# Half A of a four-block attention kernel: four rows in flight, and float32 value products in quarters of the columns

## The chip, the cores and the metric

One core of a Trainium2 chip. The metric is the device time of one execution in microseconds (us); less is better. The engines are TensorE (PE in the rows, its weight loads PEld), VectorE (DVE), ScalarE (ACT), GpSimd (POOL) and SyncE (SP, which here only issues DMA). Each walks its own list of instructions in order; semaphores join them.

## The reference

A batch of 8 rows of 128 tokens, 256 features each, goes through four blocks, in float32:

```
h  = rms_norm(x) * w ;  q,k,v = where(vm, h @ v_qkv, h @ l_qkv)      # vm: which expert a token has
x += where(vm, ctx @ v_dense, ctx @ l_dense)                         # ctx: causal attention, 16 heads of 16, rotary
x += cross_attention(rms_norm(x), ctx_1024) @ cdense_w               # 16 heads of 8
x += where(vm, mlp_v(rms_norm(x)), mlp_l(rms_norm(x)))               # silu(gate) * up @ down, 688 wide
x  = memory_block(x, ctx_1024)                                       # attention of one head, a gate with a bias, a norm
x += tanh(g1) * attention(layernorm(x), ctx_1024) @ Wo               # "media": 16 heads of 64, masked
x += tanh(g2) * gelu(layernorm(x) @ W1) @ W2
x  = memory_block(x, ctx_1024)
```

A softmax row is exp(s - max) divided by its sum, and the output is that times the values.

## The kernel before, in words

**Three stages.** Half A does the self attention and the cross attention of each of the 8 rows. At its end a row's normalised tokens are scattered to DRAM, sorted by expert (`sorted_x`, a DMA that GpSimd issues, line 581). The tile stage runs the gated MLP over 9 sorted tiles of 128 tokens, each with the weights of one expert. Half B gathers a row back (`back`) and does the memory block m0, media attention, the feed-forward part and the memory block m1.

**Slots and order.** A row works in one of three slots (`SLOTS = 3`, class `Slot`), a set of SBUF buffers; row r + 3 takes the slot of row r, so at most three rows are in flight. Each half is a list of named steps (`HALF_A`, `TILE`, `HALF_B`). In what order the steps of all rows stand in each engine's list is written out in the string `ORDER`: a sign says which engine takes the next step of which row (digits TensorE, capitals ScalarE, small letters VectorE). GpSimd walks VectorE's list. The eight banks of PSUM are handed out along the same order: a step that fills a bank waits until its earlier content is drained.

**Attention in half A** (`attention`, for each engine). The 16 heads go in 4 units of 4. A unit's steps before the change:

- S: TensorE computes the scores of 4 heads into one bank (self in pairs of units), VectorE takes the negated maxima (L834), ScalarE does four exponentials (L642) into `pr`, which has room for two units.
- T: TensorE transposes the four heads (`turn`, L1083). ScalarE casts the result to float16 (`pT_hi`, L633), VectorE subtracts that from it (`pT_lo`, L853): a probability is the sum of two float16 numbers.
- V: TensorE multiplies, for each head, the two parts as the stationary operand with the values (L1169). The values stand as three bf16 parts side by side, and a column of ones beside them gives the softmax's sum.
- N: VectorE adds the three parts (L862), takes the reciprocal of the sum (L865) and scales (L873) into `on_a`.

After the four units `oT` (self) or `coT` (cross) turns `on_a` back with transposes, ScalarE evacuates, and `dense` or `cdense` follows. The splitting of the values into parts is done by ScalarE (L611) and VectorE (L1004 to L1006 for self, L968 to L971 for cross, where L968 belongs to the keys).

Media attention in half B works otherwise, in float32: the exponentials also deliver their sums (`accum_out`, for each an ACTIVATION_READ_ACCUMULATOR), VectorE takes the reciprocal (step R, L839), GpSimd scales `pr` (L572), TensorE transposes, VectorE copies (L848), and the values are the stationary operand, 64 columns wide, two heads beside each other in the array (L1159).

**Loads.** SP issues nearly all loads, in the order of its program (`get`, L422). `w_down` and `norm_w` come at the start. W_mem and W_gate of the memory blocks are loaded once the last row's `encT` is filled, Wkv and Wq right behind, as their places come free. Then SP waits for all scatters and loads the first tiles (L481); each tile's result goes to `sorted_y` (L497). Before the last of these stores SP issues the 3 MB of Wo, W1 and W2.

**The gates' bias** is split into three bf16 parts by VectorE in row 0's `cdense` step (`bias_parts`, L821 to L826) and added by a product with ones (in L1092).

Of the kernel before, what the change touches and what calls it, by code (L numbers as in the profile page):

```python
# [37 lines left out]
LAGS = {"S": 0, "T": 1, "V": 2, "N": 3}  # L39
SLOTS = 3  # L40
PAIRED = ("self",)

POOL_SETUP, DVE_SETUP, SMALL = 6 + 3 * 2 * SLOTS, 16, 4
# [30 lines left out]
def attention_steps(a):  # L74
    def stage(s, n):
        if s == "S" and a in PAIRED:
            return step(f"{a}.S{n}", [f"{a}.score.{n + k}" for k in range(2) if n % 2 == 0], [f"{a}.score.{n}"])
        if s == "S":
            return step(f"{a}.S{n}", [f"{a}.score.{n}"])
        if s == "T":  # L80
            return step(f"{a}.T{n}", [f"{a}.pT.{n}"])
        if s == "V":
            return step(f"{a}.V{n}", [f"{a}.pv.{n}"], [])
        return step(f"{a}.N{n}", [], [f"{a}.pv.{n}"])
    return [stage(s, n - lag) for n in range(UNITS + LAGS["N"]) for s, lag in LAGS.items() if 0 <= n - lag < UNITS]


def media_steps():


    of = {"S": lambda n: ([f"media.score.{n + k}" for k in range(2) if n % 2 == 0], [f"media.score.{n}"]),
          "R": lambda n: ([], []),
          "T": lambda n: ([f"media.pT.{n}"], [f"media.pT.{n}"]),
          "V": lambda p: ([f"media.pv.{p}"], [f"media.pv.{p}"])}
    return [step(f"media.{s}", *of[s[0]](int(s[1]))) for s in "S0 S1 R0 R1 T0 T1 S2 V0 S3 R2 R3 T2 T3 V1".split()]
# [6 lines left out]
def memory_steps(m):  # L102
# [18 lines left out]
    step("oT", ["oT"]),  # L121
# [5 lines left out]
    step("coT", ["coT"]),  # L127
# [21 lines left out]
    *media_steps(),  # L149
# [145 lines left out]
def build(nc, t, out):  # L295
# [3 lines left out]
    with ExitStack() as ctx:  # L299
# [293 lines left out]
        def _(act):  # L593
# [30 lines left out]
            def attention(w, a, stage, n):  # L624
# [730 lines left out]
```

## Time and profile before

| | |
|---|---|
| median of 3 runs | 683.93 us (683.76 to 684.49) |
| the profiled execution | 682.49 us |
| its span, first to last instruction | 680.6 us |
| mean granted TensorE clock | 0.935 of 2.4 GHz |
| busy in the span | PE 576.0, PEld 426.4, DVE 350.1, ACT 326.4, POOL 101.1 us |
| last scatter of half A landed | 282.2 us after the span's start |
| first product of the first tile | 289.4 us |

Busy time is a union over an engine's instructions. A float32 matmul is two records, and a record's duration is longer than the distance to the next, because matmuls are pipelined; distances between starts are the better price. A duration in a chain of waits is what the instruction added to the chain. The granted clock is TensorE's share of full speed, with two levels, 1.2 and 2.4 GHz.

### The profile page before, as it was taken

The numbers are of one execution on the slowest core, as the hardware profiler recorded it, in microseconds if no ns is written. First come the engines' busy times: TensorE is split into PE (matmuls) and PEld (weight loads), VectorE is DVE, ScalarE is ACT, GpSimd is POOL, SyncE is SP. The second block draws the span as 40 slices with busy tenths as digits, with TensorE's granted clock in tenths as the row PEclk, the third lists the DMA queues.
The fourth block names the chain that finished last, engine by engine and source line by source line (L and its number), as shares of the span: only waits on it lengthen the run. The fifth ranks groups of instructions, "written<-read, shape, count | busy, mean of one in ns | idle before, by whom it ended". The sixth has DMA issues, their size and how long they took to land.

```text
span 680.6 us, 10622 instructions
## 1 busy us (share of the span) xinstructions
PE 576.0 (85%) x3738; PEld 426.4 (63%) x3738; DVE 350.1 (51%) x868; ACT 326.4 (48%) x1064; POOL 101.1 (15%) x214
## 2 busy tenths in 40 slices
PE   3986867868978867599999489999999989999895
PEld 1655545645655546366666368787878768779673
DVE  2676977877596774322223254344264363552323
ACT  2556838583575844122222247452463545624533
POOL 2300111111001001100000123211131032221201
PEclk9997869899797977799999699999999999999999
DMA  8900000000000410101013300000000000000000
GB/s 283 306 0 1 1 9 0 9 9 1 8 1 9 140 63 8 32 9 38 25 39 112 112 0 2 1 1 17 1 16 15 1 18 1 1 16 2 0 1 24
DMA packets 17634, 22.73 MB, mean 33 GB/s; under 512 B 2120, under 2 KB 14895, under 8 KB 17455
## 3 DMA queue, kind: packets, MB, share of 16 engines
q1 hardware_dynamic: 16126, 18.21, 8.2%
q0 software_dynamic: 768, 2.10, 1.0%
q10 hardware_dynamic: 688, 1.73, 0.7%
q8 instruction: 32, 0.52, 0.3%
q14 instruction: 20, 0.16, 0.1%
HBM read 17.58 MB, written 4.46 MB: 32 GB/s over the span
## 4 chain that ended last, share of the span: by engine, by line
PE 67%; DVE 13%; ACT 9%; issue 6%; DMA 2%; POOL 2%; POOLq 0%; ACTq 0%; DVEq 0%; SPq 0%
PE bank L1092 28%; PE bank L1100 11%; PE bank L1083 10%; PE bank L1216 6%; PE bank L1229 3%; ACT pr L642 3%; PE bank L1127 3%; DVE pT L853 2%; PE bank L1159 2%; DVE mx L834 2%; PE bank L1134 1%; PE bank L1109 1%; DMA tt_i<-in_types_T 1%; ACT pT L633 1%; ACT g L652 1%
## 5 line engine op out<-in xcount | busy, mean ns | idle before, releaser
L1092 PE MATMUL bank<-w_ring,g 128*128 128x256 f32 (+1 forms) x544 | 154.3, 434 | 4.8 <-ACT g L606 2.4
L642 ACT ACTIVATE pr<-bank,mx 128x128 f32<-128x128 f32 x384 | 118.2, 385 | 33.3 <-DVE mx L834 33.1
L1092 PEld LDWEIGHTS bank<-w_ring,g 128*128 128x128 f32 x544 | 103.1, 196 | 42.2 <-issue 32.0
L606 ACT ACTIVATE g<-bank 128x256 f32<-128x256 f32 (+2 forms) x136 | 56.3, 430 | 117.8 <-PE bank L1083 73.3
L1083 PE MATMUL bank<-cst,pr 128*128 128x128 f32 (+1 forms) x438 | 70.9, 294 | 11.4 <-ACT pr L642 9.4
L834 DVE TENSOR_REDUCE mx<-bank 128x4 f32<-128x512 f32 x96 | 63.6, 683 | 32.9 <-PE bank L1134 21.7
L1083 PE MATMUL bank<-cst,g 128*128 128x128 f32 (+1 forms) x248 | 50.1, 309 | 33.4 <-DVE g L906 11.3
L1083 PEld LDWEIGHTS bank<-cst,pr 128*128 128x128 f32 (+1 forms) x438 | 52.9, 149 | 25.5 <-issue 15.1
L1083 PEld LDWEIGHTS bank<-cst,g 128*128 128x128 f32 (+1 forms) x248 | 31.1, 150 | 50.6 <-issue 32.8
L1100 PE MATMUL bank<-g,w_ring 128*128 128x128 f32 x512 | 60.8, 276 | 1.2 <-ACT g L652 1.0
L556 POOL TENSOR_SCALAR vare<-var 128x1 f32<-128x1 f32 x56 | 11.0, 197 | 340.1 <-ACT g L621 267.9
L1100 PEld LDWEIGHTS bank<-g,w_ring 128*128 128x128 f32 x512 | 58.6, 192 | 3.6 <-issue 3.4
L853 DVE TENSOR_TENSOR pT<-bank,pT 128x512 f16<-128x512 f32 x64 | 43.6, 685 | 10.5 <-ACT pT L633 10.1
L572 POOL TENSOR_TENSOR pr<-pr,rec 128x512 f32<-128x512 f32 x32 | 33.1, 1039 | 101.4 <-DVE rec L839 101.2
L1216 PE MATMUL bank<-w_ring,pr 128*128 x144 | 45.4, 467 | 1.2 <-ACT pr L652 1.2
L652 ACT ACTIVATE g<-bank,cols 128x128 f32<-128x128 f32 (+1 forms) x64 | 24.6, 436 | 35.8 <-PE bank L1083 35.8
L633 ACT CAST pT<-bank 128x512 f16<-128x512 f32 x64 | 38.4, 612 | 3.6 <-PE bank L1083 3.4
L1216 PEld LDWEIGHTS bank<-w_ring,pr 128*128 128x128 f32 x144 | 27.2, 195 | 15.6 <-issue 3.7
L560 POOL TENSOR_TENSOR rstd<-vare,minus_half 128x1 f32<-128x1 f32 x56 | 31.8, 568 | 4.7
L882 DVE SCALAR_TENSOR_TENSOR pr<-pr,bank 128x384 f32<-128x384 f32 (+1 forms) x18 | 9.2, 512 | 40.6 <-PE bank L1216 29.0
L642 ACT ACTIVATION_READ_ACCUMULATOR pr<-bank,mx 128x1 f32 x128 | 28.1, 220 | 0.0
L1042 DVE SCALAR_TENSOR_TENSOR x<-bank,tgates,x 128x256 f32<-128x256 f32 x16 | 7.7, 481 | 39.4 <-PE bank L1092 39.4
(154 smaller groups left out, 816.3 us busy)
## 6 DMA issues: line engine op xcount, KB each, us to landing
w_ring<-in_L_xattn_W SPq DMA_DIRECT2D x2, 1024.0 KB, 9.0
sorted_x<-w_ring SPq DMA_DIRECT2D x9, 128.0 KB, 2.5
pT<-sorted_x SPq DMA_DIRECT2D x9, 128.0 KB, 2.1
sorted_y<-pr SPq DMA_DIRECT2D x9, 128.0 KB, 1.7
x<-in_x SPq DMA_DIRECT2D x8, 128.0 KB, 4.5
w_ring<-in_L_xattn_W_gate SPq DMA_DIRECT2D x2, 512.0 KB, 4.8
w_ring<-in_L_xattn_Wkv SPq DMA_DIRECT2D x1, 1024.0 KB, 8.5
w_ring<-in_L_xattn_Wq SPq DMA_DIRECT2D x1, 1024.0 KB, 4.9
```

The costliest lines, as they stand in the source:

```text
L560: nc.gpsimd.tensor_tensor(m.rstd[:, c:c + 1], m.vare[:, c:c + 1], minus_half[:], ALU.pow)\
L572: nc.gpsimd.tensor_tensor(p_, p_, m.rec[:, u % 2, :].unsqueeze(2).broadcast_to([P, 4, P]), ALU.mult)\
L606: nc.scalar.activation(to, of(b), func, **kw).then_inc(gone(w, name), 1)
L633: nc.scalar.copy(m.pT_hi[:, n % 2, :], b[:, :]).then_inc(sig[f"hi_{half}"], 1)
L642: i = nc.scalar.activation(m.pr[:, n % 2, h * P:(h + 1) * P], b[:, h * P:(h + 1) * P], exp, bias=m.mx[:, n % 3, h:h + 1], **kw)
L652: i = nc.scalar.activation(to[:, c], b[:, c * n:(c + 1) * n], ACT.Identity if kw else copy, scale=cols[:, k, c:c + 1], **kw)
L834: nc.vector.tensor_reduce(m.mx[:, n % 3, :], s, AX.X, ALU.max, negate=True)\
L853: nc.vector.tensor_tensor(m.pT_lo[:, n % 2, :], b[:, :], m.pT_hi[:, n % 2, :], ALU.subtract)\
L1083: i = nc.tensor.transpose(b[0:s.shape[1], k * P:(k + 1) * P], s, ident)
L1092: i = mm(b[:, 0:width], stationary, moving, start=k == 0, stop=k == len(pairs) - 1)
L1100: i = mm(b[:, k * T:(k + 1) * T], weights(c, o), xT_(c), start=c == 0, stop=c == n_in - 1)
L1216: i = mm(b[:, 0:hi - lo], m.xT[:, c, :], w_gu[:, bass.ds(which[k], 1), c, u, lo:hi].rearrange("p e n -> p (e n)"), start=c == 0, stop=c == 1)
```

## The change

- `SLOTS` becomes 4 for half A (2 for the tiles and 3 for half B, as before). The fourth slot's buffers lie mostly over `w_down`, over `norm_w` and over the unused end of `w_ring_3` (where W_gate is loaded later). So `w_down` is loaded after the last row's cross value product, and W_mem, W_gate and `norm_w` after the last scatter of that slot, all by SP, ahead of the first tile. Wkv and Wq now stand ahead of these in SP's program.
- Self and cross attention take media's way: sums from the exponentials, reciprocal (R), scaling on GpSimd, transposes, a float32 copy on VectorE. The probabilities of all four units are kept (`pT` and `pT_rest`), and there is one V step for a row: 16 float32 products, the values as stationary operand, 32 columns wide, filled up with zeros, so that four units stand beside each other in the array. It yields the transposed output at once: N, `oT` and `coT` go, and ScalarE evacuates the V step's bank into `oT`.
- The values are no longer split; ScalarE copies them into zeroed 32-wide places (`values`), which GpSimd clears at the start.
- The bias of the gates is added by a float32 product; `bias_parts` goes.
- `ORDER` is written anew. Near its end TensorE has, for half A's last row and after: `k2` and `v2` of rows 0 and 1 between that row's cross steps, then the tiles, with `m0.mp` of rows 0 and 1 and `k2` of row 2 between tiles. Before, `k2`, `v2` and `m0.mp` of rows 0 and 2 stood ahead of the tiles, those of row 1 behind them.

The core of the diff (the string and repeated edits left out):

```diff
-SLOTS = 3
-PAIRED = ("self",)
+SLOTS = {"A": 4, "F": 2, "B": 3}
+PAIRED = ("self", "media")
...
+    order = "S0 S1 R0 R1 T0 T1 S2 V0 S3 R2 R3 T2 T3 V1" if a == "media" else "S0 S1 R0 R1 T0 T1 S2 S3 R2 R3 T2 T3 V0"
...
+        slots = [Slot(sb, s) for s in range(SLOTS["B"])]
+        over_down, over_norm = w_down[:].rearrange("p i e n -> p (i e n)"), norm_w[:].rearrange("p k n -> p (k n)")
+        slots.append(Slot(sb, 3, (over_down[:, 0:1024], sb("g2_3", [P, 1024]), over_norm[:, 0:256], sb("keo_3", [P, 512])[:],
+                                  over_norm[:, 256:512], w_ring_3[:, 1024:2048], w_ring_3[:, 2048:2432],
+                                  over_down[:, 1024:2048], over_down[:, 2048:3072])))
...
+            wait_filled(sp, last["qkv"], "v")
+            get("kv2", w_kv2, t["L2_xattn_Wkv"])
+            wait_filled(sp, last["dense"], "dense")
+            get("q2", w_q2, chunks(t["L2_xattn_Wq"]))
+
+            sp.wait_ge(zeroed, 16 * TILES)
+            wait_filled(sp, Place(plan, B - 1, "A"), "cross.pv.0")
             for e, n in enumerate("vl"):
                 w = t[f"L0_xattn_{n}_down"]
                 get("down", w_down[:, 0:FFC - 1, e, :], chunks(w[0:(FFC - 1) * P, :]))
                 get("down", w_down[0:FFL, FFC - 1, e, :], w[(FFC - 1) * P:FF, :])
...
             wait_filled(sp, last["enc.T"], "encT")
-            sp.wait_ge(dve_setup, DVE_SETUP)
-            sp.wait_ge(zeroed, 16 * TILES)
+            sp.wait_ge(scattered[3], 16 * len(range(3, B, SLOTS["A"])))
             for k, b in enumerate((1, 3)):
                 get("m", w_memT[:, k, :], t[f"L{b}_xattn_W_mem"])
                 get("m", w_gateT[:, k], chunks(t[f"L{b}_xattn_W_gate"]))
+                get("m", norm_w[:, k, :], t[f"L{b}_xattn_norm_w"].partition_broadcast(P))
...
-                if stage == "T" and a != "media":
-                    b = wait_filled(act, w, f"{a}.pT.{n}")
-                    if n >= 2:
-                        wait_filled(act, w, f"{a}.pv.{n - 2}")
-                    nc.scalar.copy(m.pT_hi[:, n % 2, :], b[:, :]).then_inc(sig[f"hi_{half}"], 1)
+                if stage == "V" and a != "media":
+                    c = 2 if a == "self" else 1
+                    evacuate(w, f"{a}.pv.0", m.oT[:, 0:c, :].rearrange("p c t -> p (c t)"), lambda b: b[:, 0:c * T])
...
                     for h in range(4):
-                        kw = {"accum_out": m.psum[:, n % 2, h:h + 1]} if a == "media" else {}
                         i = nc.scalar.activation(m.pr[:, n % 2, h * P:(h + 1) * P], b[:, h * P:(h + 1) * P], exp,
-                                                 bias=m.mx[:, n % 3, h:h + 1], **kw)
+                                                 bias=m.mx[:, n % 3, h:h + 1], accum_out=m.psum[:, n % 2, h:h + 1])
...
-                if what == "media" and n[0] == "R":
-                    u = int(n[1])
-                    pool.wait_ge(ready[w.slot]["rec"], w.at(UNITS, u + 1))
+                if what in ATT and n[0] == "R":
+                    u, (half_, turn, per, _) = int(n[1]), ATT[what]
+                    pool.wait_ge(ready[w.slot][f"rec_{half_}"], w.at(per * UNITS, turn * UNITS + u + 1))
...
-                    b = fill(w, f"{a}.pv.{n}", f"{a}.pT.{n}")
+                    b = fill(w, f"{a}.pv.0", *(f"{a}.pT.{u}" for u in range(UNITS)))
                     for h in range(4):
-                        hi, lo = (part[:, n % 2, h * P:(h + 1) * P] for part in (m.pT_hi, m.pT_lo))
-                        v = values(w, a, n, h)
-                        o = b[:, h * 3 * (width + 1):(h + 1) * 3 * (width + 1)]
-                        for k, p_ in enumerate((hi, lo)):
-                            i = mm(o, p_, v.rearrange("p s d -> p (s d)"), start=k == 0, stop=k == 1)
-                    done(w, i, f"{a}.pv.{n}")
+                        for u in range(UNITS):
+                            c, v = (h // 2, m.v_self[:, h // 2 * 8 + 2 * u + h % 2, :]) if a == "self" else \
+                                (0, m.v_cross[:, 4 * u + h, :])
+                            i = mm(b[32 * u:32 * u + 32, c * P:(c + 1) * P], v,
+                                   (m.pT if u < 2 else m.pT_rest)[:, u % 2, h * P:(h + 1) * P],
+                                   start=h == 0, stop=h == 3, skip_group_check=True)
+                    done(w, i, f"{a}.pv.0")
...
+                    need("bias", 2)
                     product(w, f"{mb}.gate", H, [(m.lT[:, c, :], w_gateT[:, k, c, :]) for c in range(4)]
-                            + [(onesb[:], b_parts[:, k, :])], f"{mb}.mcT")
+                            + [(ones[:], b_gate[:, k, :])], f"{mb}.mcT")
```

## Rows read from the trace of the kernel before

**Rows 1.** by stretch: length, busy PE PEld DVE ACT POOL (x instructions), clock, DMA

```profile
36.00:252.00 216.00, 170.28 (x1179) 113.47 (x1177) 164.59 (x423) 136.83 (x432) 19.48 (x41) 0.88 0.05 18
252.00:289.40 37.40, 23.46 (x136) 17.09 (x134) 16.83 (x49) 13.04 (x41) 5.44 (x9) 0.72 0.09 31
289.40:367.30 77.90, 76.62 (x311) 52.15 (x312) 22.32 (x46) 20.89 (x60) 0.00 (x0) 0.98 0.08 24
...
384.00:680.60 296.60, 273.44 (x1968) 223.12 (x1968) 126.35 (x300) 140.63 (x489) 62.87 (x101) 0.99 0.02 7
```

**Rows 2.** shares of the chain of waits, 40 to 265 us, by line

```profile
by line: PE bank L1092 23.6%; PE bank L1083 13.7%; ACT pr L642 7.0%; issue 7.0%; DVE pT L853 6.0%; DVE mx L834 3.4%; PE bank L1109 3.0%; ACT pT L633 2.9%; DVE sums L862 2.4%; PE bank L1169 2.4%; DVE g L873 1.9%; DVE rec L865 1.8%; POOL rstd
```

**Rows 3.** groups by line: operation, names, count | busy us, mean ns

```profile
L853 DVE TENSOR_TENSOR pT<-bank,pT 128x512 f16<-128x512 f32 x64 | 43.6, 685 | 10.5 <-ACT pT L633 10.1
L633 ACT CAST pT<-bank 128x512 f16<-128x512 f32 x64 | 38.4, 612 | 3.6 <-PE bank L1083 3.4
L572 POOL TENSOR_TENSOR pr<-pr,rec 128x512 f32<-128x512 f32 x32 | 33.1, 1039 | 101.4 <-DVE rec L839 101.2
...
L848 DVE COPY pT<-bank 128x512 f32<-128x512 f32 x32 | 21.6, 684 | 6.7 <-PE bank L1083 6.4
L862 DVE TENSOR_REDUCE sums<-bank 128x68 f32<-128x204 f32 (+1 forms) x64 | 19.9, 311 | 0.0
...
L1169 PE MATMUL bank<-v_self,pT 128*128 128x51 bf16 x256 | 13.8, 200 | 8.9 <-DVE pT L853 8.3 <-ACT pr L642 0.6
...
L873 DVE TENSOR_TENSOR g<-sums,rec 128x64 f32<-128x64 f32 (+1 forms) x64 | 13.3, 208 | 2.2
...
L1169 PE MATMUL bank<-v_cross,pT 128*128 128x27 bf16 x256 | 11.5, 179 | 5.5 <-DVE pT L853 5.1 <-ACT pr L642 0.3
...
L1006 DVE TENSOR_TENSOR v_self<-g,v_self 128x256 bf16<-128x256 f32 x8 | 3.4, 428 | 0.3
...
L970 DVE CAST v_cross<-g 128x128 bf16<-128x128 f32 x8 | 1.9, 232 | 0.3
```

**Rows 4.** pieces of the chain of waits, 76 to 98 us: start, us, what

```profile
82.10 0.33 DVE w_ring L821
...
86.71 0.69 DVE w_ring L826
```

**Rows 5.** timeline in half A: start, us, engine, line, operation

```profile
186.08 1.19 ACT L642 ACTIVATE pr<-bank,mx 128x128 f32<-128x128 f32 x4
```

**Rows 6.** timeline in half B, 400 to 422 us

```profile
407.26 0.37 ACT L642 ACTIVATE pr<-bank,mx 128x128 f32<-128x128 f32 x1 [1.76 <-DVE mx L834]
...
408.55 0.21 ACT L642 ACTIVATION_READ_ACCUMULATOR pr<-bank,mx 128x1 f32 x1
...
417.21 1.09 PE L1159 MATMUL bank<-pT,v 128*64 128x128 f32 x16
...
418.23 0.66 PE L1083 MATMUL bank<-cst,pr 128*128 128x128 f32 x4
...
418.73 1.95 PE L1100 MATMUL bank<-g,w_ring 128*128 128x128 f32 x16
...
420.51 1.04 PE L1083 MATMUL bank<-cst,pr 128*128 128x128 f32 x8
```

**Rows 7.** a piece of the chain of waits, 262 to 290 us

```profile
282.23 3.42 DMA pT<-sorted_x
```

**Rows 8.** timeline of the SP queue

```profile
221.84 0.33 SPq L422 DMA_DIRECT2D w_ring<-in_L_xattn_W_mem  x1
```

**Rows 9.** DMA issues on the page: count, KB each, us to landing

```profile
w_ring<-in_L_xattn_Wkv SPq DMA_DIRECT2D x1, 1024.0 KB, 8.5
```

**Rows 10.** line 497, the stores to sorted_y, landing times

```profile
DMA to landing us min/median/max: 1.7/1.7/9.0
```

**Rows 11.** timeline behind the tiles, 354 to 400 us

```profile
369.70 2.05 PE L1100 MATMUL bank<-encT,w_ring 128*128 128x128 f32 x16
```

**Rows 12.** groups by line and form: the bias product of half B

```profile
L1092 PE MATMUL bank<-b_parts,onesb 3*128 3x256 bf16 x16 | 4.4, 278 | 0.0
```

More of the change, by code:

```diff
@@ L74, in attention_steps, with fills @@
 def attention_steps(a):
-    def stage(s, n):
+    def fills(s, n):
         if s == "S" and a in PAIRED:
[L77 to L95, printed above, removed]
+            return [f"{a}.score.{n + k}" for k in range(2) if n % 2 == 0], [f"{a}.score.{n}"]
+        return {"S": [f"{a}.score.{n}"], "R": [], "T": [f"{a}.pT.{n}"], "V": [f"{a}.pv.{n}"]}[s], None
+    order = "S0 S1 R0 R1 T0 T1 S2 V0 S3 R2 R3 T2 T3 V1" if a == "media" else "S0 S1 R0 R1 T0 T1 S2 S3 R2 R3 T2 T3 V0"
+    return [step(f"{a}.{s}", *fills(s[0], int(s[1]))) for s in order.split()]
 def norm_steps(n):
@@ L126 @@
     *attention_steps("cross"),
-    step("coT", ["coT"]),
     step("cdense", ["cdense"]),
@@ L297, in build @@
     plan = Plan(steps)
-    walk = {e: [(Place(plan, row), half, name) for to, row, half, name, *_ in steps if to == e] for e in ("pe", "act", "dve")}
+    walk = {e: [(Place(plan, row, half), half, name) for to, row, half, name, *_ in steps if to == e] for e in ("pe", "act", "dve")}
     with ExitStack() as ctx:
@@ L513, in _ @@
             nc.gpsimd.memset(starts[:, 0:1], 0.0).then_inc(pool_setup, 1)
-            wide = [(m.v_self, DS) for m in slots] + [(m.v_cross, DC) for m in slots]
-            for v, width in wide:
-                for part, one in enumerate((1.0, 0.0, 0.0)):
-                    nc.gpsimd.memset(v[:, :, part, width:width + 1], one).then_inc(pool_setup, 1)
+            nc.gpsimd.memset(ones[:], 1.0).then_inc(pool_setup, 1)
+            for m in slots:
+                for v in (m.v_self, m.v_cross):
+                    nc.gpsimd.memset(v, 0.0).then_inc(pool_setup, 1)
             pool.wait_ge(pool_setup, POOL_SETUP)
@@ L717, in step @@
                     if w.row >= 2:
-                        before = Place(plan, w.row - 2)
+                        before = Place(plan, w.row - 2, "A")
                         wait_filled(act, before, f"cross.score.{UNITS - 1}")
@@ L1148, in attention @@
                 if stage == "T":
-                    if a == "media":
-                        pe.wait_ge(sig["normed"], w.at(UNITS, n + 1))
-                    turn(w, f"{a}.pT.{n}", [m.pr[:, n % 2, h * P:(h + 1) * P] for h in range(4)], f"{a}.score.{n}")
+                    pe.wait_ge(sig[f"normed_{half}"], w.at(per * UNITS, order * UNITS + n + 1))
+                    turn(w, f"{a}.pT.{n}", [m.pr[:, n % 2, h * P:(h + 1) * P] for h in range(4)])
                 if stage == "V" and a == "media":
```

266 lines of the change are left out of this document (103 added, 163 removed).

## The prediction

> **What bounds the kernel now.** I read the stretches first, because one share for the whole span would mix three different limits. In half B (384 us to the end) TensorE is busy 273.4 of 296.6 us, with its clock at 0.99, and in the tile stage 76.6 of 77.9 us: there time is TensorE work [rows 1]. In the settled part of half A, 36 to 252 us, TensorE is busy 170.3 of 216.0 us (0.79), VectorE 164.6, ScalarE 136.8, GpSimd only 19.5, and the granted clock is 0.88. So no engine is full; three rows hand work from one engine to the next, and TensorE is often left without any. Between 252 and 289 us the last rows drain at clock 0.72.
>
> The chain of waits of 40 to 265 us says who holds it up: TensorE's own lines lead, but the fp16 copy (L633, 2.9%), the sums (L862, 2.4%) and the scaling (L873, 1.9%) of the old attention stand on it [rows 2].
>
> **The change part by part.** *VectorE in half A.* Out go 64 sums (19.9 us), 64 scalings (13.3) and the splitting of the values, six lines of 1.9 to 3.4 us, by their shapes 15.7 together [rows 3]. The reciprocals stay 64. The 64 subtractions at 685 ns become 64 copies at 684 ns: nothing. The bias splitting of row 0 runs without a break from 82.10 to 87.40 us, and there it is the chain [rows 4]: 5.3 us straight off the path, with VectorE's queue behind it. VectorE loses some 54 of its busy us.
>
> *ScalarE in half A.* The 64 casts go (38.4 us). Each unit's four exponentials now deliver sums: four without took 1.19 us [rows 5], four with them run from 407.26 to 408.76, 1.50 us [rows 6]; 64 x 0.31 = 20 us. Net some -18. The two evacuations of each row's turned output become two of the same size: nothing.
>
> *GpSimd.* 64 more scalings at 1039 ns [rows 3], 66.5 us, between the exponentials and the transposes. Added latency per unit: 1.04 + 0.31 - 0.61 (the cast) = 0.74 us. In half B the same scaling stands in the same place, and TensorE still reaches 0.92 there, so with other rows to work on it is hidden; without them it is the first rival. GpSimd walks its list in order: a scatter or a root waits behind a scaling, and the reverse.
>
> *Waits.* Three are new in the ordered lists. A unit's transposes wait for GpSimd's scaling instead of the exponentials; behind them in TensorE's list stand the other rows' products. The reciprocal waits on VectorE for its unit's exponentials; behind it stand other rows' maxima, for which ScalarE waits. The one value step waits for the copies of all four units, where the first of four old ones waited for one; what it issues is the row's last product before `dense` or `cdense`, so the row is late by it, and the turning back by transposes and its wait (coT, oT) are saved in exchange. I give these no term of their own: they are in the share of TensorE below, and the rivals price them.
>
> *TensorE in half A.* Out go 512 records of the old value products (13.8 + 11.5 us) [rows 3] and 24 transposes. In come 16 value steps of 32 records, float32, 32 columns wide, four beside each other. The nearest row is half B's step: 16 records in pairs, 1.02 us from its start to that of the next instruction [rows 6]. If four run as well beside each other as two, a step takes 1.02 us; if no better than two, 2.04. That is 16 to 33 us against 25.3 and the transposes (24 x 0.11 = 2.7). I take the work as unchanged (-12 to +5). The pairs cost 1.02 us where 16 full-width records took 1.78 (418.73 to 420.51), so half of that, 0.89, would be ideal; the 0.13 left is what a step loses.
>
> The Trainium skill (TensorEngine Tiling (Array Packing), Key Properties) says that changing the tiling mode drains the engine; the old value steps needed no change of mode, the new ones need one in and one out. By the rule, with the 0.13 us taken for each of 32 changes, the step would add 4.2 us and the sum below would be -9.5 instead of -13.7. The row agrees that something is lost, but shows it once per step, inside the 1.02.
>
> *The stage.* Of the 216 us, a clock of 0.88 means 24% at half rate: 52 us, of which 41 busy at the share of 0.79, worth 20.5 us at full rate. With the fourth row and lighter VectorE and ScalarE (164.6 and 136.8 less what was said) I put the share at 0.85, midway between this stage and half B's 0.92, and half of the clock's loss back: (170.3 - 10) / 0.85 = 188.6 us, -27.4, the bias chain included. Bounds for this case: 0.82 gives 195.5 (-20.5), 0.88 gives 182.2 (-33.8).
>
> *From half A to the tiles.* w_down (1376 KB) is loaded after the last row's value product, beside that row's last steps, and is needed only by the first down product: nothing, as long as it clears the queue before the tiles. SP then waits for the last scatter, issues six more loads (for each of two blocks W_mem of 128 KB, W_gate of 512 KB and norm_w of 128 KB: 1536 KB), and only then the first tile's. Today the tile's load lands 3.42 us after the scatter [rows 7]. An issue costs SP 0.33 us [rows 8], six 2.0. Wkv, the last of 2304 KB on that queue, landed 8.5 us after its issue [rows 9], so 1536 KB take 5.7: 7.7 against 3.42, +4.3. Behind the tile load wait its transposes, and everything after them. Lower end 2.0 (the issues alone); upper 7.3, since the last sorted_y store, issued behind 3 MB, landed after 9.0 instead of 1.7 [rows 10]. A gain is excluded: nothing leaves that queue.
>
> *Tile stage.* In the written order row 2's k2 and the projections of rows 0 and 1 now stand between the tiles; before, they filled gaps ahead of and behind them. k2 is 16 records, 2.05 us [rows 11], a projection as many columns as 8: 2.05 + 2 x 1.03 = 4.1 us, all on the path. Lower end 2.8, as 1.3 us there are idle.
>
> *Half B.* The bias product goes from one bf16 record of 256 columns to two float32 records. 16 records of 128 columns take 1.78 us, so two of 256 take 0.445; the bf16 one is a quarter, 0.11 (its 278 ns are latency) [rows 12]. 16 x 0.334 = 5.3 us on a full TensorE. Ends: 0 (in gaps) and 7.1 (if the old one was free).
>
> Start: eight clears of 128x512 replace 18 small ones on GpSimd, under the wait for the first loads; the moved scatter wait and the loads of Wkv and Wq keep their cover: nothing.
>
> Sum: -27.4 + 4.3 + 4.1 + 5.3 = -13.7. The profiled execution took 682.5 us, so 668.8; the median shown, 683.9, is 1.4 higher, so **670**.
>
> **The rivals.** *Slower: GpSimd's queue holds the rows.* Place: between exponentials and transposes of all 64 units. Price: 0.74 us latency plus one foreign scaling ahead in the queue, 1.04; 64 x 1.78 / 4 rows in flight = 28.5 us, against what surely leaves the chain: 7.2% of 225 us = 16.2, and 5.3. Stage +7.0, with the other terms +20.7: 703.2, in the median 705. It decides from 7.8 us, where the gain no longer pays the other terms: 0.49 us uncovered per unit. For it: 19.5 + 66.5 us in one ordered list. Against: half B.
>
> *The fourth row brings nothing* (eight banks of PSUM and one ordered list on TensorE leave it no room): the share stays 0.79, only the 5.3 us go: 682.5 - 5.3 + 13.7 = 690.9, median 692. Against: a row now holds one bank for its value products, not four.
>
> *Denser than forecast:* half B's share 0.92 and the whole clock loss back: (170.3 - 20.5) / 0.92 = 162.8, -53.2; sum -39.5: 643, median 644. For it: VectorE's load drops by a third. Against: TensorE's work per row is less than in half B.
>
> **How the numbers follow.** Forecast 0.54, GpSimd's queue 0.14, no room 0.14, denser 0.18. With the ends of its terms, the forecast's own range is 655 (-33.8 + 2.0 + 2.8 + 0) to 682 (-20.5 + 7.3 + 4.1 + 7.1). The range of 8 in 10 takes in the no-room case and nearly the denser one, and leaves out the queue's upper half: 645 to 696. A measurement tells 0.2% (1.4 us) from no change. Faster 0.71 (denser, and nearly all of the forecast), same 0.04, slower 0.25 (the two others less a little).
>
> **What would show it.** The last scatter should land near 255 us instead of 282; between 36 us and there TensorE at 0.85, clock over 0.9, GpSimd some 85 us. Value steps of about 1.02 us. The first tile load landing some 7.7 us after the last scatter; two float32 bias records of 256 columns per block in half B. The forecast is wrong if transposes wait for GpSimd's scalings, if a value step takes 2 us, or if the drain of the last four rows grows.

## The result and the profile after

The kernel after takes **675.33 us** (median of 4 runs, 673.84 to 676.62) beside 683.98 for the kernel before on the same chip: ratio **0.9872**, interval 0.985 to 0.9893. That is 8.65 us faster where 13.7 were forecast. The profiled execution took 675.05 us, 7.4 less than the one of before. Of one run below (three rows by my scheduler), three of twelve executions were in a slower state with a lower clock; its numbers leave them out.

Where the 7.4 us come from is read from three marks: the issue of the last scatter (half A ends), the first product of a tile, the first gather (half B begins). In the kernel before, rows of the timelines of GpSimd and TensorE (start, us, engine, line, operation, and in brackets the idle time of the engine before it with what ended it) and of the table by stretch (length, busy PE PEld DVE ACT POOL with instructions, clock, DMA):

```profile
279.64 1.07 POOL L581 DMA_INDIRECT sorted_x<-g,place  x1 [1.16 <-DVE g L1023]
...
289.38 10.97 PE L1216 MATMUL bank<-w_ring,pr 128*128 x32 [0.49 <-ACT pr L652]
...
379.59 1.00 POOL L586 DMA_INDIRECT g<-sorted_y,place  x1 [98.88 <-DMA sorted_y<-pr]
```

```profile
379.59:680.60 301.01, 274.13 (x1970) 223.42 (x1970) 127.78 (x302) 141.10 (x490) 65.78 (x104) 0.98 0.03 8
289.38:379.59 90.21, 83.68 (x346) 57.04 (x346) 23.70 (x48) 21.30 (x62) 0.00 (x1) 0.97 0.18 59
```

The same two views of the kernel after:

```profile
261.57 1.07 POOL L573 DMA_INDIRECT sorted_x<-g,place  x1 [1.16 <-DVE g L969]
...
276.31 1.00 PE L1155 MATMUL bank<-w_ring,pr 128*128 x1 [0.49 <-ACT pr L641]
...
369.48 1.00 POOL L578 DMA_INDIRECT g<-sorted_y,place  x1 [106.84 <-DMA sorted_y<-pr]
```

```profile
36.00:235.00 199.00, 159.66 (x1161) 108.80 (x1159) 124.10 (x269) 129.78 (x609) 78.62 (x99) 0.91 0.03 11
235.00:276.31 41.31, 18.08 (x131) 12.72 (x131) 12.74 (x27) 10.94 (x48) 10.13 (x13) 0.70 0.34 109
276.31:369.48 93.17, 84.81 (x358) 58.64 (x358) 24.90 (x51) 22.91 (x65) 0.00 (x1) 0.98 0.17 57
369.48:673.20 303.72, 279.90 (x1986) 227.97 (x1986) 125.98 (x300) 138.64 (x486) 66.56 (x104) 0.98 0.03 8
```

| stretch | before | after | change | forecast |
|---|---|---|---|---|
| to the last scatter's issue | 279.64 | 261.57 | -18.1 | -27.4 |
| from there to the first tile product | 9.74 | 14.74 | +5.0 | +4.3 |
| tiles, to the first gather | 90.21 | 93.17 | +3.0 | +4.1 |
| half B, to the end | 301.01 | 303.72 | +2.7 | +5.3 |

Two terms came within 1.1 us, half B grew by half of what was put, and half A missed by 9.3 us. Beside [rows 1] its settled part shows TensorE's work at the 160 us I had put (159.66), the clock at 0.91 instead of 0.88, VectorE at 0.62 of the stretch instead of 0.76, GpSimd at 0.40 instead of 0.09. But TensorE's share is 0.80, not 0.85. From 36 us to the issue of the last scatter, before and after:

```profile
36.00:279.64 243.64, 189.41 (x1293) 127.78 (x1292) 178.26 (x466) 147.51 (x466) 23.85 (x49) 0.86 0.06 19
```

```profile
36.00:261.57 225.57, 176.62 (x1287) 120.85 (x1285) 136.84 (x296) 139.84 (x653) 87.69 (x111) 0.89 0.05 17
```

So TensorE is busy 0.78 of this stretch in both kernels. Of the 18.1 us, 12.8 are busy time of TensorE (its clock rose from 0.86 to 0.89) and 5.3 are its idle time.

What one execution can tell of half A: in the six runs below whose half A has the same instructions in the same order, the last scatter was issued at 258.2 to 259.4. The profiled execution above was 3 us later. So experiments are compared by stages, against 258.5 where half A is meant.

The new value step, 32 records in quarters of the columns, and the instruction behind it in TensorE's timeline (`w_down` is here the fourth slot's buffer for the probabilities):

```profile
229.04 1.08 PE L1108 MATMUL bank<-w_down,v 128*32 128x128 f32 x32 [1.03 <-DVE w_down L829]
230.05 0.70 PE L1037 MATMUL bank<-w_cdense,g 128*128 128x256 f32 x2
```

From start to start it took 1.01 us, where 1.02 was taken, by the same measure, and 2.04 was the bound. And who TensorE waits for in half A, from the waits of 36 to 250 us (engine, line, waited for: us in total, times, longest; `w_down` again stands for buffers of the fourth slot):

```profile
PE bank L1028 <- POOL pr L564: 7.6, 7, 2.3
...
PE bank L1028 <- DVE g L964: 6.2, 4, 4.5
PE bank L1108 <- DVE g L829: 6.1, 6, 2.3
...
PE bank L1028 <- POOL w_down L564: 5.5, 2, 3.9
...
PE bank L1108 <- DVE w_down L829: 2.2, 2, 1.2
```

Transposes waiting for GpSimd's scaling lead, 13.1 us together: a sign by which the forecast was to be called wrong. How much of it is on the path, the run with the scaling nearly left out had to say. Behind it stands the value step's wait for the last copies (L1108), 8.3 us, which no run took apart.

### The profile page after: what moved, and what is told of

Same layout as the page of the kernel before. It is cut to its first block, busy times and chain, and to the rows that moved or that the text cites. A ratio compares the mean times of both kernels' runs of the same rounds, so it can differ in the third digit from the quotient of the medians.

```text
span 673.2 us, 10645 instructions
## 1 busy us (share of the span) xinstructions
PE 565.4 (84%) x3730; PEld 422.7 (63%) x3730; DVE 300.3 (45%) x683; ACT 316.4 (47%) x1254; POOL 170.6 (25%) x269
## 4 chain that ended last, share of the span: by engine, by line
PE 69%; DVE 10%; ACT 8%; issue 5%; DMA 3%; POOL 3%; SPq 1%; POOLq 0%; ACTq 0%; DVEq 0%
PE bank L1037 27%; PE bank L1045 11%; PE bank L1028 11%; PE bank L1155 7%; PE bank L1168 3%; ACT pr L631 3%; DVE mx L814 3%; PE bank L1072 2%; PE bank L1097 2%; PE bank L1108 2%; PE bank L1066 2%; POOL pr L564 1%; SPq L413 1%; DMA pT<-sorted_x 1%; DVE g L829 1%
## 5 line engine op out<-in xcount | busy, mean ns | idle before, releaser
L1037 PE MATMUL bank<-w_ring,g 128*128 128x256 f32 (+1 forms) x544 | 148.6, 423 | 5.6 <-ACT g L598 3.0
L564 POOL TENSOR_TENSOR pr<-pr,rec 128x512 f32<-128x512 f32 x80 | 82.8, 1040 | 152.2 <-DVE rec L819 151.8
L631 ACT ACTIVATION_READ_ACCUMULATOR pr<-bank,mx 128x1 f32 x320 | 70.8, 221 | 0.0
L1028 PE MATMUL bank<-cst,pr 128*128 128x128 f32 x374 | 60.6, 298 | 8.3 <-POOL pr L564 7.8
L1028 PEld LDWEIGHTS bank<-cst,pr 128*128 128x128 f32 x374 | 47.6, 153 | 20.9 <-POOL pr L564 12.6
L1028 PE MATMUL bank<-cst,g 128*128 128x128 f32 (+1 forms) x192 | 38.0, 303 | 24.8 <-DVE g L862 9.6
L548 POOL TENSOR_SCALAR vare<-var 128x1 f32<-128x1 f32 x56 | 11.3, 201 | 182.4 <-ACT g L613 126.2
L1028 PEld LDWEIGHTS bank<-cst,g 128*128 128x128 f32 (+1 forms) x192 | 23.9, 149 | 38.0 <-issue 26.6
L829 DVE COPY pT<-bank 128x512 f32<-128x512 f32 x56 | 37.5, 679 | 13.4 <-PE bank L1028 13.1
L578 POOL DMA_INDIRECT g<-sorted_y,place x8 | 8.7, 1087 | 108.3 <-DMA sorted_y<-pr 106.8
L819 DVE RECIPROCAL rec<-psum 128x4 f32<-128x4 f32 x96 | 16.1, 171 | 35.6 <-ACT pr L631 28.6
```

The lines of the kernel that those rows point to most:

```text
L564: nc.gpsimd.tensor_tensor(p_, p_, m.rec[:, u % 2, :].unsqueeze(2).broadcast_to([P, 4, P]), ALU.mult)\
L631: i = nc.scalar.activation(m.pr[:, n % 2, h * P:(h + 1) * P], b[:, h * P:(h + 1) * P], exp, bias=m.mx[:, n % 3, h:h + 1], accum_out=m.psum ...
L829: nc.vector.tensor_copy(to[:, n % 2, :], b[:, :]).then_inc(gone(w, f"{a}.pT.{n}"), 1)
L1028: i = nc.tensor.transpose(b[0:s.shape[1], k * P:(k + 1) * P], s, ident)
L1037: i = mm(b[:, 0:width], stationary, moving, start=k == 0, stop=k == len(pairs) - 1)
```

## The experiments

All edits are made on the kernel after; ratios are against the kernel before, so the base is 0.9872.

**The tiles' loads first.**

```diff
-            for k, b in enumerate((1, 3)):
-                get("m", w_memT[:, k, :], t[f"L{b}_xattn_W_mem"])
...
             load_tile(0)
             load_tile(1)
+            for k, b in enumerate((1, 3)):
+                get("m", w_memT[:, k, :], t[f"L{b}_xattn_W_mem"])
...
```

> SP issues the first two tile loads right behind its wait for the last scatter, and the six loads of W_mem, W_gate and norm_w behind them; nothing else is changed. Theory (the six loads delay the tiles): from the last scatter's landing to the first product of a tile 11.3 us go back to some 7.2, the time falls by 4.0 us against the changed kernel, ratio to the kernel before 0.981. Rival (the tile stage is bound further on, by its own chain or by the loads that now land later): the first product comes earlier, the time does not, ratio 0.987.

Measured: 666.97 us, ratio 0.9769 (0.9746 to 0.9792). SP's queue in the kernel after, then in this one (start, us, line, what is loaded from where):

```profile
265.09 0.35 SPq L413 DMA_DIRECT2D w_ring<-in_L_xattn_W_mem  x1
...
268.63 0.51 SPq L413 DMA_DIRECT2D norm_w<-in_L_xattn_norm_w  x1
269.31 0.80 SPq L473 DMA_DIRECT2D pT<-sorted_x  x2
```

```profile
262.06 0.82 SPq L469 DMA_DIRECT2D pT<-sorted_x  x2
262.93 1.58 SPq L413 DMA_DIRECT2D w_ring<-in_L_xattn_W_mem  x1
```

TensorE's transposes of the first tile, in the kernel after, in this one, and in the kernel before:

```profile
274.71 1.12 PE L1028 MATMUL bank<-cst,pT 128*128 128x128 f32 x4 [16.23 <-DMA pT<-sorted_x]
```

```profile
265.43 1.11 PE L1028 MATMUL bank<-cst,pT 128*128 128x128 f32 x4 [9.98 <-DMA pT<-sorted_x]
```

```profile
287.80 1.09 PE L1083 MATMUL bank<-cst,pT 128*128 128x128 f32 x4 [4.94 <-issue]
```

The last scatter was issued at 258.55 and the first tile product began at 267.03: 8.5 us instead of 14.7. So the six loads cost 6.3 us, not the 4.3 of the forecast. Of these, 4.2 are SP's six issues (265.09 to 269.31), and 2.0 are the tile's load itself, which needs 5.4 us from its issue to the transposes behind the six loads and 3.4 ahead of them. The comparison of before and after had hidden part of it: before, the tile's load landed at 282.23 + 3.42 = 285.65 [rows 7] and TensorE began its transposes only at 287.80, with 2 us between that the profile puts down to "issue". The tile stage kept its length (92.6 us), so nothing was given back.

**w_down behind the tiles as well.**

```diff
-            for e, n in enumerate("vl"):
-                w = t[f"L0_xattn_{n}_down"]
...
             load_tile(0)
             load_tile(1)
+            for e, n in enumerate("vl"):
+                w = t[f"L0_xattn_{n}_down"]
...
```

> As the run with the tiles' loads first, and the four loads of w_down too stand behind the first two tile loads (ahead of W_mem, W_gate and norm_w). Theory (the last rows' scatters land later beside w_down's 1376 KB: 3.5 us from issue to landing for the last one instead of 2.6): the last scatter lands 2.6 us after its issue, the time falls by another 1 us, ratio 0.9755. Rival (the first down product now waits for w_down, which is issued some 6 us later): the tile stage grows by 2 to 4 us, ratio 0.980 to 0.983.

Measured: 666.68 us, 0.9776 (0.9752 to 0.9801), no difference from the run before. The scatter does land earlier (SP issues the tile's load 2.7 us behind it, not 3.5), but the transposes come 6.4 us behind the scatter instead of 6.9, and the tiles take 0.4 us longer. My "nothing" for w_down was right within what can be measured.

**The last store first, and the weights behind the gathers.**

```diff
                 if k == TILES - 1:
                     wait_filled(sp, w, "up1")
...
-                    half_b_weights()
                 wait_evacuated(sp, w, "down")
                 sp.dma_start(sorted_y[k * P:(k + 1) * P, :], tile_slots[k % 2].out).then_inc(y_sorted[k % 2], 16)
+                if k == TILES - 1:
+                    for m in range(SLOTS["B"]):
+                        sp.wait_ge(ready[m]["gathered"], 16)
+                    half_b_weights()
```

The two lines that wait for the gathers are in the second run only.

> SP issues the last tile's store of its result ahead of the 3 MB of weights for half B. Theory (the store stands behind 3 MB in the queue, and all gathers wait for it): its landing falls from 9.0 to some 2 us, the first gather comes 7 us earlier, and the time falls by 7 us, ratio 0.977. Rival (TensorE has other work while the gathers wait, or the weights are then late): under 2 us, ratio 0.985 to 0.988.

> The last tile's store goes first, and the 3 MB of half B's weights are issued only when the first three gathers have landed. Theory (in the run with the store alone first, the 3 MB then stood beside the gathers, and half of the 7 us went there: the gather reached TensorE after 7.25 us instead of 3.36): TensorE's wait at the end of the tile stage falls from 10.6 to some 3.5 us, the time by 7 us, ratio 0.977. Rival (Wo or W1 is then late for its first product): the wait moves there, ratio 0.981 or more.

Measured: 670.10 us, 0.9813 (0.9789 to 0.9837), for the store alone; 667.39 us, 0.9781 (0.9764 to 0.9797), with the weights behind the gathers. TensorE's first transposes of gathered rows and the wait ahead of them, in the kernel after, with the store first, and with the weights last:

```profile
372.84 0.69 PE L1028 MATMUL bank<-cst,x 128*128 128x128 f32 x2 [10.56 <-DVE x L959]
```

```profile
366.74 0.69 PE L1029 MATMUL bank<-cst,x 128*128 128x128 f32 x2 [7.08 <-DVE x L960]
```

```profile
362.09 0.69 PE L1031 MATMUL bank<-cst,x 128*128 128x128 f32 x2 [2.93 <-DVE x L962]
```

The same 3 MB held up first the store issued behind them, then, with the store ahead, the gathers issued beside them (from the first gather's issue to the transposes 7.25 us, else 3.4). Only when they go behind both does the wait fall from 10.56 to 2.93 us. The change did not bring this wait in, [rows 10] shows the 9.0 us in the kernel before, but it left it.

**GpSimd's scaling nearly for nothing.**

```diff
-                    nc.gpsimd.tensor_tensor(p_, p_, m.rec[:, u % 2, :].unsqueeze(2).broadcast_to([P, 4, P]), ALU.mult)\
+                    k_ = P if what == "media" else 1
+                    nc.gpsimd.tensor_tensor(p_[:, :, 0:k_], p_[:, :, 0:k_],
+                                            m.rec[:, u % 2, :].unsqueeze(2).broadcast_to([P, 4, k_]), ALU.mult)\
```

> In half A GpSimd scales one column of each head instead of 128, so self and cross attention leave out nearly all of the division by the sums; its step, its place in the queue and its signals stay, the instruction is short. Rival (GpSimd's scaling holds the rows: TensorE waits 13.1 us for it between 36 and 240 us): these waits go, and the time of half A falls by 13 us or more, ratio 0.968 or less. Theory (the order written out for TensorE and the hand-over between engines hold the rows; a wait that goes is followed by another one): 2 to 6 us, ratio 0.978 to 0.984.

Measured: 667.34 us, 0.9772 (0.9755 to 0.9789). GpSimd's groups of half A and its last scatter:

```profile
L565 POOL TENSOR_TENSOR pr<-pr,rec 128x4 f32<-128x4 f32 x46 | 9.4, 204 | 93.0 <-DVE rec L821 92.9
```

```profile
251.02 1.07 POOL L575 DMA_INDIRECT sorted_x<-g,place  x1 [1.16 <-DVE g L971]
```

A scaling takes 204 ns instead of 1040, and half A ends 7.5 us earlier than at 258.5. Neither theory had it: 64 x 0.84 us come off GpSimd, and a seventh of that comes off the path. So the step was neither hidden, as I had priced it, nor the whole bound, as the rival had it. But TensorE's share in the settled part stays where it was, 158.62 of 199 us:

```profile
36.00:235.00 199.00, 158.62 (x1200) 108.63 (x1202) 125.16 (x279) 133.38 (x628) 32.10 (x102) 0.93 0.05 16
```

The rows get through faster, but the scaling's length alone does not explain why the share is 0.80 and not 0.85.

**The float32 bias.** First with one bf16 part in half B, then with the whole part undone: in row 0 VectorE splits the bias again, nine instructions behind `mrow` (`bias_parts` as in the kernel before).

```diff
-                            + [(ones[:], b_gate[:, k, :])], f"{mb}.mcT")
+                            + [(onesb[0:1, :], b_one[:, k, :])], f"{mb}.mcT")
```

> The bias of the two gates is added by one bf16 product as before (one bf16 part, the two lower parts of the bias are left out), not by a float32 one; VectorE copies it once ahead of half B. As predicted (16 x 0.334 us on a full TensorE): half B shorter by 5.3 us, ratio 0.979. By the trace's half B, which grew by 2.7 us in all: 2.7 us or less, ratio 0.983 or more. If the float32 product lies in gaps: ratio 0.987.

```diff
+                    bias_parts()
...
-                            + [(ones[:], b_gate[:, k, :])], f"{mb}.mcT")
+                            + [(onesb[:], b_parts[:, k, :])], f"{mb}.mcT")
```

> The changed kernel with the bias part undone alone: VectorE splits the bias into three bf16 parts in row 0 as before (nine instructions in a row, 5.3 us in the trace of before), and the gates take them by one bf16 product each. Prediction's two terms (the chain stands on the path of half A, +5.3; half B shorter by 5.3, as the run with one bf16 part gave): they cancel, ratio 0.986 to 0.988, the last scatter 5 us later than 258.5. Rival (with four rows in flight the chain is covered by other rows' work): half A unchanged, ratio 0.979.

Measured: 668.22 us, 0.9785 (0.9763 to 0.9806), and 677.34 us, 0.9896 (0.988 to 0.9912). Half B of the first, by stretch:

```profile
365.33:663.70 298.37, 273.58 (x1970) 225.09 (x1970) 126.58 (x300) 138.67 (x486) 66.46 (x104) 0.98 0.03 8
```

303.7 - 298.4 = 5.3 us: the term as forecast, and TensorE's work falls by 6.3. Two other runs have the bf16 product, and their half B is shorter by less: with the part undone 299.97 us, 3.7 less than after, and in the best version at the end, with other edits beside it, 301.58, 2.1 less. So the term is 2 to 5 us.

The splitting then costs the difference of the two ratios, 0.0111 or 7.6 us (each ratio is good to 0.002, so 5.5 to 9.5), more than its 5.3. By the stage it is more still: the last scatter is 11.3 us later than at 258.5, in an execution 1.7 us above its run's median.

```profile
269.80 1.07 POOL L575 DMA_INDIRECT sorted_x<-g,place  x1 [1.16 <-DVE g L984]
```

Why it is more than 5.3, TensorE's wait behind the splitting and the stretches show (the run with the splitting first, then the kernel after):

```profile
96.55 2.08 PE L1082 MATMUL bank<-keo,norm_w 32*128 32x256 f32 x8 [3.85 <-DVE pT L844]
```


```profile
92.00:96.00 4.00, 0.69 (x4) 0.11 (x2) 3.79 (x7) 0.41 (x1) 0.00 (x0) 1.00 0.00 0
96.00:104.00 8.00, 4.75 (x18) 3.02 (x18) 7.80 (x16) 6.19 (x34) 5.25 (x8) 0.51 0.05 16
104.00:110.00 6.00, 5.82 (x49) 5.18 (x50) 2.62 (x8) 3.16 (x15) 3.42 (x5) 0.51 0.01 3
```

```profile
92.00:96.00 4.00, 2.58 (x18) 1.53 (x17) 3.97 (x9) 4.00 (x24) 3.13 (x5) 1.00 0.00 0
96.00:104.00 8.00, 6.04 (x82) 5.00 (x82) 5.03 (x13) 4.86 (x25) 5.42 (x8) 0.79 0.05 16
104.00:110.00 6.00, 5.95 (x27) 3.03 (x24) 3.62 (x8) 2.13 (x10) 2.64 (x6) 1.00 0.08 25
```

While VectorE splits, TensorE waits 3.85 us in one piece and is busy 0.69 of 4 us; then the granted clock is 0.51 for the next 14 us, half rate nearly throughout (0.79 and 1.00 in the kernel after). The wait is paid twice. In the kernel before the same chain left TensorE waiting 3.94 us up to 90.31, and its clock was 0.50 from 88 to 96 us.

**VectorE loaded again.**

```diff
                     nc.vector.tensor_copy(to[:, n % 2, :], b[:, :]).then_inc(gone(w, f"{a}.pT.{n}"), 1)
+                    if a != "media":
+                        link(nc.vector.tensor_reduce(m.bns[:, 0:4], ident.unsqueeze(1).broadcast_to([P, 4, P]), AX.X, ALU.max))
```

> In half A VectorE takes one more maximum over 512 columns (of a constant, to a place nothing reads) behind the copy of each unit's transposes, already signalled: 64 x some 0.7 us, about what the change took from VectorE. If the lighter VectorE is what made half A shorter, as the prediction's share of 0.85 supposes: 10 us or more come back, ratio 1.002 or more. If VectorE had slack, and half A gained by the bias chain and the clock alone: 4 us or less, ratio 0.993 or less.

Measured: 696.97 us, 1.0188 (1.0174 to 1.0203). The group added on VectorE, and the last scatter:

```profile
L831 DVE TENSOR_REDUCE bns<-cst 128x4 f32<-128x512 f32 x64 | 43.2, 675 | 0.0
```

```profile
283.39 1.07 POOL L573 DMA_INDIRECT sorted_x<-g,place  x1 [1.16 <-DVE g L971]
```

43.2 us of VectorE delay half A by 24.9 us, although no row waits for their result and VectorE was busy only 0.62 of the time. Each us on this engine is worth some half a us: 0.58 by the end of half A, 0.50 by the ratios. From 36 us to the last scatter VectorE is then busy 177.10 us, about what it was before the change (178.26), and that scatter is issued 3.75 us later than in the kernel before (279.64):

```profile
36.00:283.39 247.39, 183.15 (x1290) 123.81 (x1288) 177.10 (x361) 142.60 (x661) 88.87 (x112) 0.88 0.04 15
```

At the old load of VectorE nothing of half A's gain is left. This makes the lighter VectorE the likely main source of the gain, and the reading that only the bias chain and the clock gave it has fallen. It is not a full proof: the added instructions stand elsewhere than those that the change took out, and no run took them out of the old kernel.

**The order and the number of rows.** Three runs; in the first two half A's order comes from a simple list scheduler of mine, with four and with three rows; in the third it is the kernel's own order, held to three rows. In all three the few steps of half B and of the tiles that stood among half A's last ones stand behind it.

```diff
-ORDER = ("AC1B0ABa0a0babA10cAD0a13DAABaB0AbC00a0ddA12ab01B1aaca1c1bA202BcdA0b0ddciB3AcBBbbC11aaBaAA0ba1ab01CAB20b1babB"
...
...
-SLOTS = {"A": 4, "F": 2, "B": 3}
+SLOTS = {"A": 3, "F": 2, "B": 3}    
```

Only the order's text differs (its new lines are left out), and in the second run the number of rings as well.

> The changed kernel with another order for half A alone: the same steps, four rows, the same rings and banks, but each engine's list written by a list scheduler that takes the oldest row among those whose step can run; the tiles and half B keep their order, and stand behind half A. Theory (the order written out is what keeps TensorE's share at 0.80: it sends the rows through the same steps side by side, and TensorE waits in its list for one row while another is ready): the last scatter is issued 8 to 14 us earlier than at 258.5, ratio 0.967 to 0.975. Rival (the hand-over from engine to engine and GpSimd hold the rows whatever the order): within 3 us of the changed kernel, ratio 0.983 to 0.991.

> As the run before it, from the same scheduler, but with three rows in flight in half A; the float32 attention, the late loads and the rest stay as in the changed kernel. If the fourth row is what made half A shorter: the last scatter is issued 15 us or more later than with four rows by the same scheduler, ratio 0.99 or more. If the lighter attention made it and the fourth row adds little: 3 to 8 us later than with four rows, ratio 0.975 to 0.985.

> The written order of the changed kernel, with one rule added for half A: no step of row r+3 before ScalarE's last step of row r. The steps, the four rings and each row's own order stay; only three rows are in flight. (The few steps of half B and of the tiles that stood among half A's last ones now stand behind them.) If the fourth row lifts the stage, as predicted: the last scatter is issued 10 us or more later than at 258.5, ratio 1.002 or more. If the fourth row brings little: within 5 us, ratio 0.994 or less.

Measured: 688.18 us, 1.0089 (1.0067 to 1.011), with four rows by my scheduler; 680.52 us, 0.9959 (0.9936 to 0.9982), with three by the same; 751.30 us, 1.0961 (1.0925 to 1.0998), with three in the kernel's own order. My theory of the order fell: taking the oldest row that can run was slower, not faster; with four rows the last scatter was issued at 272.79, 14.3 us later than at 258.5. Its stretches show one thing that it had not reckoned with (first of the two runs by my scheduler):

```profile
70.00:76.00 6.00, 3.09 (x17) 1.83 (x14) 1.64 (x4) 3.41 (x18) 1.53 (x2) 0.71 0.00 0
76.00:92.00 16.00, 11.20 (x67) 8.28 (x66) 9.25 (x19) 10.78 (x54) 5.62 (x6) 0.50 0.01 2
```

TensorE is busy 3.09 of 6 us, and then runs 16 us at 1.2 GHz. Over 36 to 240 us the clock was 0.85, where the kernel's own order had 0.90 to 0.93. How much of the 14.3 us is the clock and how much other waits was not separated. What the fourth row is worth these three do not settle: taken away from the order written for it, it costs some 75 us (1.0961 - 0.9872); against my three rows the kernel's four are some 6 us ahead (0.9959 - 0.9872); in my own order four rows were slower than three. Order and number of rows go together, and an order for three as well tuned as the one for four was not to be had.

**The best together.** The tiles' loads first, the weights behind the gathers, and the bias split into bf16 parts again, at another place:

```diff
                     k = int(name[-1])
+                    if w.row == B and k == 0:
+                        bias_parts()
                     lo, hi = FF_PARTS[k], FF_PARTS[k + 1]
...
```

> Three edits together on the changed kernel: the first tile loads ahead of the six loads of W_mem, W_gate and norm_w; the last store first, and half B's 3 MB behind the first three gathers; the bias in three bf16 parts again, but split by VectorE behind its last step of half A, where it waits for the first tile, in place of row 0. If the three lie one behind the other on the path, their shares add up: 0.9872 less 0.0103, 0.0091 and 0.0087 is 0.959, some 655 us. If the splitting (5.3 us) is not covered there, or the loads then meet the tiles: 0.965 or more.

Measured: **653.10 us, 0.9565** (0.9539 to 0.9591), faster than both kernels, by 30.7 us and, over the ratios, by 21. VectorE's timeline, first and last of the nine instructions and the next one:

```profile
259.12 0.41 DVE L806 CAST pT<-b_gate 3x512 bf16<-3x512 f32 x1
...
263.81 0.68 DVE L811 TENSOR_TENSOR b_gate<-b_gate,pT 3x512 f32<-3x512 f32 x1
273.71 0.56 DVE L858 SCALAR_TENSOR_TENSOR pr<-pr,bank 128x384 f32<-128x384 f32 x1 [9.21 <-PE bank L1175]
```

The 5.3 us that cost 7.6 or more in row 0 cost nothing here: VectorE still waits 9.21 us behind them for the first tile.

## Why the prediction was right, and where it was not

The direction and the range held; the sum was 5 us too hopeful. Half A's term alone was 9.3 us too hopeful, and half B's, 2.6 us too high, gave part of that back.

- **The stage, -27.4, measured -18.1** (-21.1 by the 258.5 of the other executions). The step that failed is the share of 0.85, and in it "I give these no term of their own". The share did not rise: it is 0.80 in the settled part, and 0.78 up to the last scatter both before and after. The scaling on GpSimd was taken as hidden because half B hides it. Half A does not: 7.5 us, by the run without it, with which the stage would have been put at -19.9. Yet that run too has a share of 0.80, so the scaling is a term that was missing and not the reason for the share. What holds the share there is open; the value step's wait for the last copies, 8.3 us, was not tried. The 0.79 and 0.92 between which I chose the middle were shares of stages with different waits; a middle of two shares is no price.
- **TensorE's work and its clock:** 159.66 us for 170.3 - 10, but in part by luck. Half of the clock's loss back would be 0.94. The profiled execution has 0.91, a quarter of it; the four runs with the tiles' loads first, w_down behind them, the store first and one bf16 part have 0.94 in the same stretch. The relief of VectorE acts as supposed, as far as the loaded run can show it. ScalarE's was put at -18 and is -7.7 (147.51 to 139.84 us of work up to the last scatter).
- **The bias chain, 5.3 inside the stage:** on the path as argued, and dearer, 7.6 us by the ratios and 11.3 by the stage when it is put back into the new kernel, with the clock that falls behind it.
- **Half A to the tiles, +4.3, measured +5.0:** the right cause (SP's six loads ahead of the tile's) and undersized; by itself it is 6.3 us. The landing I forecast 7.7 us behind the last scatter's; TensorE's transposes, which wait for it, began 274.71 - 265.09 = 9.6 us behind it. The term that was too small is the six issues, 4.2 us for 2.0.
- **Tile stage, +4.1, measured +3.0:** near, by a wrong reason. The k2 of [rows 11] at 369.70 us already stood ahead of the first gather (379.59) before. TensorE's work there grew by 1.1 us only (83.68 to 84.81); the rest is waiting.
- **Half B, +5.3, measured +2.7:** with a bf16 bias half B took 298.4, 300.0 and 301.6 us in three runs of the new kernel and 301.0 in the kernel before. So the float32 product costs 2 to 5 us, at or below the forecast. Whether the new order gains something in half B besides, these four numbers do not show.
- **Value steps:** the price held, 1.01 us from start to start for 1.02, and with it the assumption that four quarters of the columns run beside each other as well as two halves do. The Trainium skill (TensorEngine Tiling (Array Packing), Key Properties) says that a change of tiling mode drains the engine. By that rule the prediction's estimate was 4.2 us more; the 1.01 us shows no loss beyond the one inside the 1.02.
- **The rivals.** GpSimd's queue was the right place with a price four times too high (28.5 us put, 7.5 found, for 0.84 of the 1.04 us of a scaling): other rows cover most of a scaling's latency. "The fourth row brings nothing" was right in that the share stayed at 0.80, and wrong in its time, since it left the work and the clock as they were. The denser case did not come: the stage has a clock of 0.91 and 13.1 us of waits for the scaling.

Reckoned with the runs' prices, half A's -21.1 is: the bias chain -7.6 to -11.3, the scaling +7.5, and -17 to -21 for the rest, which is the lighter VectorE and ScalarE, the fourth row and the new order together. The loaded run speaks for VectorE; what each of them holds was not separated.

## What to carry to other kernels

A load that is needed late should stand behind the small transfer that everyone waits for, in the queue and in time: here two such places cost 6 us each. The same goes for a chain of VectorE: it cost nothing once it stood where its engine waited anyway. Where several rows share the engines, the price of a step is not its latency and not zero: load an engine in such a stage with a known amount, or lighten it, and read the exchange rate (here 0.58 us per us added on VectorE, 0.14 per us taken from GpSimd). A new order is judged by the granted clock as well as by the waits it removes.

## What the runs showed that I had not expected

- A single wait of TensorE of some 4 us was followed by 14 us at half rate (granted clock 0.51, 96 to 110 us); with half of 6 us idle, 16 us at 0.50 followed.
- 3 MB on SP's queue delayed not only a store behind them (9.0 us to landing instead of 1.7) but also gathers issued by GpSimd beside them: 7.25 us to the transposes instead of 3.4.
- Executions of one kernel spread along with the clock: the best version took 652.6 to 653.1 us at mean clocks of 0.956 to 0.959, 656.5 at 0.951, and 658.3 at 0.947.
- A float32 value step in quarters of the columns, 32 records of 128 columns, took 1.01 us from start to start; half B's step in halves, 16 records, 1.02 [rows 6].
